# A chunk table from 0/1 matrices and float32 products instead of scattered entries, with ScalarE sharing the matching and counting of dst rows

**Profiler page.** How to read it: one execution, slowest core, us unless ns; L and a number is a source line. 1 busy time by engine, 2 the same in 40 slices (tenths; PEclk the granted TensorE clock), 3 DMA queues, 4 the chain that set the end, 5 groups by cost and what they waited for, 6 DMA issues and landing times. The chain is left out here.

```text
span 1543.2 us, 21221 instructions
## 1 busy us (share of the span) xinstructions
PE 1302.3 (84%) x5761; PEld 678.0 (44%) x5761; DVE 1430.2 (93%) x1343; ACT 1038.9 (67%) x2091; POOL 1009.1 (65%) x1042
## 2 busy tenths in 40 slices
PE   4004899999999999999999999999999999999920
PEld 2002445454455455545454445445544554555410
DVE  8243999999999999999999999999999999999768
ACT  0002777777777777777777777777777776667445
POOL 6777888888878888888878887887888400000063
PEclk9555899999999999999999999999999999999965
DMA  2123445454455455444555455445444432332152
GB/s 58 21 61 85 96 129 141 126 131 128 132 137 134 125 135 134 131 128 130 138 132 128 130 138 133 127 130 138 132 127 132 130 100 86 99 95 73 55 159 67
DMA packets 174702, 177.85 MB, mean 115 GB/s; under 512 B 48076, under 2 KB 131499, under 8 KB 174586
## 3 DMA queue, kind: packets, MB, share of 16 engines
q1 hardware_dynamic: 142586, 159.41, 33.3%
q0 software_dynamic: 32000, 17.09, 9.3%
HBM read 87.51 MB, written 88.73 MB: 114 GB/s over the span
## 5 line engine op out<-in xcount | busy, mean ns | idle before, releaser
L559 POOL DMA_INDIRECT split<-x_parts,edge_src x784 | 856.5, 1093 | 235.1 <-issue 225.3
L925 PE MATMUL bank_sum<-em,row_onehot 128*128 128x512 f32 x1744 | 844.0, 596 | 0.8 <-ACT sum_rows L753 0.8
L1186 DVE TENSOR_TENSOR em<-bank_prod,h_rows 128x1024 f32<-128x1024 f32 x440 | 515.6, 1214 | 37.1 <-PE bank_prod L913 33.5
L925 PEld LDWEIGHTS bank_sum<-em,row_onehot 128*128 128x128 f32 x1744 | 313.5, 190 | 199.5 <-issue 162.5
L1204 DVE TENSOR_TENSOR em<-em 128x1024 f32<-128x1024 f32 x220 | 268.0, 1219 | 2.3 <-ACT em L712 2.3
L913 PE MATMUL bank_prod<-w_rows,partsT 100*128 100x512 bf16 x880 | 268.5, 387 | 0.7 <-DVE em L1186 0.7
L1229 DVE TENSOR_TENSOR em<-em,bank_max 128x2048 f32<-128x2048 f32 x110 | 251.1, 2283 | 3.7 <-ACT node_max L744 3.6
L712 ACT ACTIVATE em<-em 128x2048 f32<-128x2048 f32 x110 | 210.8, 1916 | 0.9 <-DVE em L1229 0.9
L753 ACT COPY sum_rows<-bank_sum 128x512 f32<-128x512 f32 x218 | 127.6, 585 | 104.2 <-PE bank_sum L925 104.2
L720 ACT CAST partsT<-bank_t 96x512 bf16<-96x512 f32 x220 | 117.2, 582 | 73.2 <-PE bank_t L882 72.9
L559 POOL DMA_INDIRECT rec<-sums,rec_from_i x4 | 4.0, 1004 | 243.1 <-DMA sums<-sum_rows 242.2
(11 more groups left out here) (210 smaller groups left out, 1255.6 us busy)
## 6 DMA issues: line engine op xcount, KB each, us to landing
sums<-sum_rows SPq DMA_DIRECT2D x110, 512.0 KB
rec<-split_records SPq DMA_DIRECT2D x220, 144.0 KB
split_records<-split SPq DMA_DIRECT2D x97, 288.0 KB, 2.1
mask<-tile_table SPq DMA_DIRECT2D x110, 192.0 KB, 3.3
split<-x_parts,edge_src POOLq DMA_INDIRECT x784
rel<-tile_table SPq DMA_DIRECT2D x110, 64.0 KB
edge_feat<-in_features SPq DMA_DIRECT2D x97, 64.0 KB
flag<-tile_table SPq DMA_DIRECT2D x110, 2.0 KB
```

The costliest lines, as they stand in the source:

```text
L559: return nc.gpsimd.indirect_dma_start(out, None, src, bass.IndirectOffsetOnAxis(idx, 0))
L925: mm = nc.tensor.matmul(sums_bank(t, g)[:, :], row_onehot[:, t % RING, g, :], em[:, t % RING, s * GROUPS + g, :, :, :].rearrange("p i m o ...
L1186: V.tensor_tensor(em[:, v, 2 * j:2 * j + 2, :, :, :].rearrange("p s i m o -> p s i (m o)"), bank_prod[j % 2][:, :, :].rearrange("p s (i x) ...
```

**Starting point.**

| what | value |
|---|---|
| time, median of 3 runs | 1544.68 us (1543.7 to 1545.16) |
| profiled execution, own time | 1544.96 us |
| its span | 1543.2 us |
| VectorE (DVE) busy | 1430.2 us, 93% |
| TensorE (PE) busy | 1302.3 us, 84% |
| ScalarE (ACT) busy | 1038.9 us, 67% |
| GpSimd (POOL) busy | 1009.1 us, 65% |
| 784 gathers of source rows on GpSimd | 856.5 us, mean 1093 ns |

**Reference program.**

```python
w_m = (efeat @ W_msg + b_msg).reshape(E, in_f, -1)
w_a = (efeat @ W_attn + b_attn).reshape(E, in_f, -1)
h_src = feat[src][:, :, None]
e1 = w_m * h_src
e2 = w_a * h_src
seg_max = jax.ops.segment_max(e2, dst, num_segments=N)
ex = jnp.exp(e2 - seg_max[dst])
denom = jax.ops.segment_sum(ex, dst, num_segments=N)
attn = ex / denom[dst]
ft = jax.ops.segment_sum(e1 * attn, dst, num_segments=N)
x = _layernorm(x + ft.sum(axis=1), axis=-1)
```

**Modification.** The entries are no longer scattered. For each of the 25 columns of nodes VectorE compares the tile number and the place in the tile with ramps, which gives two matrices, one 0/1 and one with the node's start plus one in place of 1. TensorE multiplies them in float32 and adds up the 25 products in PSUM: the result holds the start at the place of each node's first chunk. Two running maxima replace five; block, edge range and node number are worked out from these. The matching of rows with segments goes through an absolute distance that ScalarE computes, with one compare on VectorE behind it, and ScalarE counts every second column by a sum of signs. GpSimd gathers all groups in order, and the stores of groups 0 and 1 and one load come earlier in the transfer queue.

```diff
 (the match of segments, VectorE; ScalarE's part below)
-                    link(V.tensor_scalar(seg_after[0:n, at, :], seg_iota[0:n, at, :], seg_before[0:n, h:h + 1], None,
-                                         ALU.is_gt))
-                    places = V.scalar_tensor_tensor(out=seg_onehot[0:n, h, at, :], in0=seg_iota[0:n, at, :],
-                                                    scalar=seg_end[0:n, h:h + 1], in1=seg_after[0:n, at, :],
-                                                    op0=ALU.is_le, op1=ALU.mult)
+                    v_eng.wait_ge(seg_far, 2 * c + h + 1)
+                    places = V.tensor_scalar(seg_onehot[0:n, h, at, :], seg_dist[0:n, h, at, :], seg_half[0:n, h:h + 1],
+                                             None, ALU.is_le)
...
-            for j in range(COLS):
+            for j in range(0, COLS, 2):
                 v_eng.wait_ge(sub_ps, j + 1)
...
-            link(V.tensor_copy(entry[:, :, 0], node_iota[:, 0:NODE_COLS]))
...
-            V.tensor_tensor(entry[:, :, 1], chunk0[:, :], blk0[:, 0:NODE_COLS], ALU.subtract).then_inc(entry_ready, 1)
+            link(V.tensor_scalar(place_i[:, :], chunk0_i[:, :], 8, None, ALU.arith_shift_right))
+            link(V.tensor_copy(place_tile[:, :], place_i[:, :]))
+            V.tensor_scalar(place_val[:, :], start[:, 0:NODE_COLS], 1.0, None, ALU.add)
+            link(V.scalar_tensor_tensor(out=place_col[:, :], in0=place_tile[:, :], scalar=-float(WIDE), in1=chunk0[:, :],
+                                        op0=ALU.mult, op1=ALU.add))
+            for j in range(NODE_COLS):
+                n = NODE_P + 1 if j == 0 else NODE_P
+                V.tensor_scalar(place_rows[0:n, j, 0:TILES], row_iota[0:n, 0:TILES], place_tile[0:n, j:j + 1],
+                                place_val[0:n, j:j + 1], ALU.is_equal, ALU.mult)
+                V.tensor_scalar(place_cols[0:n, j, :], wide_iota[0:n, :], place_col[0:n, j:j + 1], None,
+                                ALU.is_equal).then_inc(place_ready, 1)
+            link(V.tensor_scalar(ident[:, :], row_iota[:, :], part_iota[:, 0:1], None, ALU.is_equal))
+            for q in range(PREP_FIRST):
+                rest1(q)
+                rest2(q - 1)
             v_eng.wait_ge(loads, 32)
...
-            v_eng.wait_ge(table_landed, 16)
-            for a in range(COLUMNS):
-                link(V.tensor_tensor_scan(filled[:, a, :], zeros[0:TILES, 0:WIDE], table[:, :, a], 0.0,
-                                          ALU.add, ALU.max))
+            v_eng.wait_ge(marks_ready, 1)
+            link(V.tensor_scalar(c_mark[:, :], marks_ps, 0.0, None, ALU.is_gt))
+            link(V.tensor_tensor(c_begin[:, :], c_mark[:, :], chunk_iota[:, :], ALU.mult))
+            for a, marks in ((0, c_begin[:, :]), (1, marks_ps)):
+                link(V.tensor_tensor_scan(filled[:, a, :], zeros[0:TILES, 0:WIDE], marks, 0.0, ALU.add, ALU.max))
...
 (TensorE)
+            for j in range(NODE_COLS):
+                n = NODE_P + 1 if j == 0 else NODE_P
+                pe.wait_ge(place_ready, j + 1)
+                mm = nc.tensor.matmul(marks_ps, place_rows[0:n, j, 0:TILES], place_cols[0:n, j, :],
+                                      start=(j == 0), stop=(j == NODE_COLS - 1))
+            mm.then_inc(marks_ready, 1)
...
 (ScalarE)
+            act.wait_ge(mid_ready, 1)
+            for c in range(COLS // SEG_COLS):
+                for h in range(2):
+                    at = slice(c * SEG_COLS, (c + 1) * SEG_COLS)
+                    nc.scalar.activation(seg_dist[0:SEG_P, h, at, :], seg_iota[0:SEG_P, at, :], ACT.Abs,
+                                         bias=seg_mid[0:SEG_P, h:h + 1]).then_inc(seg_far, 1)
+            part1(0)
+            part1(1)
+            act.wait_ge(edge_ready, 1)
+            for j in range(1, COLS, 2):
+                act.wait_ge(sub_ps, j + 1)
+                since(act, sub_signed, j // 2 - 1)
+                nc.scalar.activation(sub_sign[:, j // 2 % 2, :], count_banks[j % len(count_banks)][:, 0:SEG], ACT.Sign,
+                                     bias=node_edge[:, j:j + 1], scale=-1.0,
+                                     accum_out=sign_sum[:, j // 2:j // 2 + 1]).then_inc(sub_signed, 1)
...
 (GpSimd)
             pool.wait_ge(xs_stored, 16)
-            gather_features(0)
-            gather_features(1)
-            pool.wait_ge(entry_ready, 1)
-            pool.wait_ge(zeroed, 16)
-            for j in range(NODE_COLS):
-                n = NODE_P + 1 if j == 0 else NODE_P
-                nc.gpsimd.indirect_dma_start(chunk_d, bass.IndirectOffsetOnAxis(chunk0_i[0:n, j:j + 1], 0),
-                                             entry[0:n, j, :], None).then_inc(entry_stored, 16)
-            for q in range(2, PREP_FIRST):
-                gather_features(q)
-            for q in range(PREP_FIRST, PREPS + 2):
+            for q in range(PREPS + 2):
                 gather_features(q)
                 rest1(q - 1)
                 rest2(q - 2)
...
 (SyncE)
-            sp.dma_start(chunk_d.rearrange("(t j) c -> t (j c)", t=TILES), zeros[0:TILES, :]).then_inc(zeroed, 16)
...
+            store_prep(0)
+            store_prep(1)
+            load_prep(PREP_RING)
...
-            store_prep(0)
-            store_prep(1)
-
-            sp.wait_ge(entry_stored, 16 * NODE_COLS)
-            sp.dma_start(table[:, :, :], chunk_d.rearrange("(t j) c -> t j c", t=TILES)).then_inc(table_landed, 16)
```

More of the change, by code:

```diff
@@ L52 @@
 WORDS = H_AT + SLOTS * H_WORDS
-COLUMNS = 5
+CARRIES = 2
 LAST_BASE = NUM_BLOCKS - P
@@ L100, in gnn_kernel @@
         ident = sb("ident", [P, P])
-        ident16 = sb("ident16", [P, P], BF16)
         before = sb("before", [P, P])
-        zeros = sb("zeros", [P, COLUMNS * WIDE])
+        wide_iota = sb("wide_iota", [P, WIDE])
+        zeros = sb("zeros", [P, 2 * WIDE])
         slot_iota = sb("slot_iota", [P, GROUPS, SLOTS, FEAT])
@@ L122, in gnn_kernel @@
         seg_open = sb("seg_open", [P, 1])
+        seg_mid = sb("seg_mid", [P, 2])
+        seg_half = sb("seg_half", [P, 2])
         seg_index = sb("seg_index", [P, 2], F16)
         node_shift = sb("node_shift", [P, COLS])
+        node_edge = sb("node_edge", [P, COLS])
+        sign_sum = sb("sign_sum", [P, COLS // 2])
         start = sb("start", [P, COLS])
@@ L135, in gnn_kernel @@
         chunk0_i = sb("chunk0_i", [P, NODE_COLS], I32)
-        entry = sb("entry", [P, NODE_COLS, COLUMNS])
+        place_i = sb("place_i", [P, NODE_COLS], I32)
+        place_tile = sb("place_tile", [P, NODE_COLS])
+        place_col = sb("place_col", [P, NODE_COLS])
+        place_val = sb("place_val", [P, NODE_COLS])
         has_edges = sb("has_edges", [P, NODE_COLS])
@@ L141, in gnn_kernel @@
         f_rec = sb("f_rec", [TILES, 4, FEAT])
[L144 to L147, removed]
+        filled = sb("filled", [TILES, CARRIES, WIDE])
+        tile_ends = sb("tile_ends", [CARRIES, TILES + 1])
+        tile_carry = sb("tile_carry", [TILES, CARRIES])
+        node_carry = sb("node_carry", [TILES, 1])
+        c_mark = sb("c_mark", [TILES, WIDE])
+        c_next = sb("c_next", [TILES, WIDE])
+        c_start_i = sb("c_start_i", [TILES, WIDE], I32)
+        c_blk_i = sb("c_blk_i", [TILES, WIDE], I32)
         c_node = sb("c_node", [TILES, WIDE])
@@ L216, in gnn_kernel @@
         bank_sum = ps("bank_sum", [P, BOTH])
+        count_banks = [bank_prod[0][:, 0, :], bank_prod[0][:, 1, :], bank_prod[1][:, 0, :], bank_prod[1][:, 1, :],
+                       bank_t[0][:, :], bank_t[1][:, :]]
         def sums_bank(t, g):
@@ L225, in gnn_kernel @@
         seg_iota = em_flat[:, 0:cells].rearrange("p (c n) -> p c n", c=COLS)
-        seg_after = em_flat[:, cells:cells + cells // 2].bitcast(F16).rearrange("p (c n) -> p c n", c=COLS)
-        seg_onehot = em_flat[:, 2 * cells:3 * cells].bitcast(F16).rearrange("p (h c n) -> p h c n", h=2, c=COLS)
-        rows_at = 3 * cells
+        seg_dist = em_flat[:, cells:3 * cells].rearrange("p (h c n) -> p h c n", h=2, c=COLS)
+        seg_onehot = em_flat[:, 3 * cells:4 * cells].bitcast(F16).rearrange("p (h c n) -> p h c n", h=2, c=COLS)
+        rows_at = 4 * cells
         seg_rows = em_flat[:, rows_at:rows_at + 2 * SEG].bitcast(I32).rearrange("p (h e) -> p h e", h=2)
@@ L231, in gnn_kernel @@
         sub_less = em_flat[:, rows_at + 3 * SEG:rows_at + 4 * SEG].bitcast(BF16).rearrange("p (u e) -> p u e", u=2)
+        sub_sign = em_flat[:, rows_at + 4 * SEG:rows_at + 5 * SEG].bitcast(BF16).rearrange("p (u e) -> p u e", u=2)
+        place_rows = em_flat[:, 0:NODE_COLS * P].rearrange("p (j t) -> p j t", j=NODE_COLS)
+        place_cols = em_flat[:, NODE_COLS * P:NODE_COLS * (P + WIDE)].rearrange("p (j c) -> p j c", j=NODE_COLS)
+        marks_ps = bank_prod[1][0:TILES, 1, 0:WIDE]
         def region(at, k, width):
@@ L261, in gnn_kernel @@
         loads = sem("loads")
-        zeroed = sem("zeroed")
         consts = sem("consts")
@@ L265, in gnn_kernel @@
         seg_landed = sem("seg_landed")
```

(120 more changed lines are left out.)

8 lines of the change are left out of this document (removed).

**Effect.** The changed kernel takes 1498.26 us (median of 4 runs, 1497.02 to 1499.87) where the kernel before takes 1544.92 us: ratio 0.97, 95% interval [0.9683, 0.9716], 46.7 us less.

A forecast was written before the change was run, and what follows sets the result against it. The prediction took GpSimd's path to set the start of the tiles: 41 us off, 35 to 38 remaining, about 36 us earlier, with the tiles unchanged. It forecast 1508 us, 8 times in 10 between 1499 and 1518.

The forecast's parts named there:

- The path: Start before the 110 tiles: table's path and GpSimd's path must both move; GpSimd's sets the start, about 36 us earlier; tiles unchanged.
- GpSimd's term: GpSimd's path ahead of the tiles: loses scatters (37 us) and wait for entries (about 4), 41 in all; 35 to 38 remain.
- The sign of the correction: GpSimd's gathers at the start: some expected to be slow beside the new compares, leaving 35 to 38 of 41 us saved.
- The table's term: Building the chunk table on VectorE and TensorE: ready near 56 to 62 us instead of 88, 26 to 32 us earlier.
- The slack of the table's path: Table's path at the start: had slack behind GpSimd, read from ScalarE's wait of 13 us, so GpSimd's path sets the start.
- the late end of the forecast: Chunk table at the start: forecast to stand near 56 to 62 us instead of 88; 62 is the late end.
- The strongest way to slower: The 110 tiles: gathers and transfers meet VectorE in another phase, 0.5 us more per tile, 55 us, ending at 1564; slower 0.03.

**Why the prediction was right in its path and wrong in its size.**

The main cause: GpSimd reaches its first subtraction, which ScalarE needs before it can go on to the first tile, at 77.31 us instead of 122.77, 45.5 us earlier; the first exponents come 46.0 us earlier, and the rest of the run is as long as before (1292.8 and 90.6 us against 1292.7 and 90.9). With the 25 scatters put back on GpSimd and the new table kept, the kernel took 1539.4 us, and ScalarE waited 45 us for GpSimd with its table data at hand. The rows of GpSimd, first of the kernel before (a gather beside the old match, the first scatter, the awaited subtraction), then a gather of the changed kernel beside the new match:

```profile
16.73 2.80 POOL L559 DMA_INDIRECT split<-x_parts,edge_src  x1 [0.30 <-issue]
44.91 1.07 POOL L602 DMA_INDIRECT chunk_table<-entry,chunk_i  x1 [4.61 <-DVE entry L1082]
122.77 0.44 POOL L579 TENSOR_TENSOR in_rest<-edge_feat,split 128x128 f32<-128x128 f32 x1
...
17.34 1.27 POOL L581 DMA_INDIRECT split<-x_parts,edge_src  x1 [0.30 <-issue]
```

- The path. The prediction said that GpSimd's sequence sets the start and the tiles stay as they are. That held.
- The size of GpSimd's term was the step that failed. The prediction took 41 us off (scatters 37, wait for the entries 4) and then gave back 3 to 6 for gathers that it expected to be slow beside the new compares: 35 to 38, and so 1508 us. The sign of the correction was wrong. Beside the compares, 0.26 us apart, the gathers took 0.94 us as ever. And the first 16 gathers, which took 25.6 us before, took 21.6: the old match ran eight passes of 1.09 and 1.95 us back to back, beside which three gathers took 2.4 to 2.8 us; the new one runs four of 1.09 us with gaps. With the old match and counting put back into the changed kernel, gathers of 2.4 to 2.8 us came back and the subtraction was 4.0 us later. So 37.4 (scatters) + 4.3 (wait for the entries) + 4.0, less 0.3 for a later first gather and slightly slower later ones, is the 45.5 measured. The trace before showed the slow gathers at 16 to 25 us; the prediction did not price them.
- The table's term, 26 to 32 us, came out at 31.5 (88.16 to 56.65), but not quite for the reasons given. The counting had run to 39.4 us and not to 44, as the prediction read it. The products were ready at 50.3, since they ran beside the compares and took 14.4 us, not 19; VectorE's other work filled the rest.
- That passes on VectorE hold up gathers was tried by itself: four compares of 1.09 us, put where VectorE waits, made three gathers take 1.5 to 1.9 us, and the subtraction came 2.1 us later. The Trainium skill, on its page "SBUF — State Buffer", section "Who interferes with whom", says that a VectorE instruction in a two-port mode, or with two SBUF inputs against a GpSimd instruction that reads SBUF, holds the port pair that it shares with GpSimd for the whole instruction. The trace agrees in that the slow gathers of both kernels mostly end 0.1 us behind the end of a VectorE pass. Those passes are the compares of 1.09 us, which have one input; they do 1,664 elements in little over half the 1.95 us of the pass with two, but that they run in a two-port mode is not shown.
- ScalarE's share in matching and counting is worth 7.4 us on the kernel before (1537.97 us with it alone), through GpSimd: 3.3 us by quicker gathers (the first 16 took 22.3 us) and 4.3 by entries that are there when GpSimd wants them. The other 39 us come with the scatters that the products replace; with products and scatters both, the first exponents came within 0.7 us of those with ScalarE's share alone. Taken out of the changed kernel it costs 6.6 us of start, 4.0 by gathers and 2.7 by the transfer queue.
- The slack of the table's path. The prediction read 13 us of slack from ScalarE's wait for GpSimd and kept it behind GpSimd's path. In the changed kernel that wait is still 6.2 us, yet a table made 10.6 us later moved the first exponents by 9.5 us. The real slack is 1.1 to 1.3 us: the queue issues the load of the seventh group of edges (group 6) behind the table's stores, and GpSimd then stands without indices. The two paths ended nearly level; that GpSimd's stayed the longer one was in part luck. Had the table come at 62 us, the late end of the forecast, the start would have been about 4 us later (an estimate from these two runs).
- One part was not tried alone. The change issues the load of the sixth group at 53.6 us, ahead of the table's stores; GpSimd asks for it at 67.2. The next load, which still stands behind them, is issued at 74.4. Left in its old place, the sixth group's load would have held GpSimd up by 7 us or more (an estimate from these times), and the gain would have been smaller by about as much.
- The strongest way to slower, tiles 0.5 us longer through another phase of GpSimd against VectorE, did not come about in the changed kernel, but it exists: with GpSimd's subtractions one group earlier, one load earlier in the queue and three moved operations, an execution of 1528 us had tiles of 12.3 us in place of 11.84. There GpSimd's subtractions took 580 and 1355 ns instead of 439 and 433. A wait that keeps them behind VectorE's two-input passes brought all six executions to 1487 to 1490 us.

**What to carry to other kernels.**

Where two engines each feed the first tile, move both paths in the sum, and price what the change takes away from beside an engine as well as from it: slow neighbours in the old trace are part of the gain. Slack read from one wait is only an upper bound; look also at what the in-order transfer queue issues behind the work that may get later. When a loop has two stable periods, look at what a helper engine's instructions overlap with in each, and pin them with a wait that costs nothing in the good one.

**What the runs showed of the hardware.**

GpSimd's indirect gathers, 0.94 us each alone, took up to 2.80 us beside back-to-back VectorE passes of 1664 elements (1.09 and 1.95 us), but 0.94 us beside 50 compares of 110 and 256 elements; there it was the compares that were now and then 0.56 us instead of 0.35. In the tiles a gather beside the four passes with two SBUF inputs takes 1.97 us; VectorE's first and third of them stay at 1.21 us, with gathers and without (behind 1200 us). What costs is a subtraction in that place: it and VectorE hold each other up (580 and 1355 ns for 439 and 433, and 1.45 and 0.91 us for 1.21 and 0.68), tile after tile, and the period stays at 12.3 us until GpSimd has done its last subtraction at 1209 us.
